# Picking every 32nd row by matmul in the first two edge passes of a graph layer

## What was changed

In the first two passes, too, the windows of a pass now go two at a time (12 pairs in each pass, and one window over), and the 32nd step's row is picked by matmul as in the last windows; the third pass is as it was. The matmuls of the projections are put between the chunks of the picking. The two PSUM banks that this needs (4 and 5) come out of the ring, which has 4 rows there, not 8.

```diff
@@ -57,6 +57,10 @@
 PASS = PAIRS + 1
 TWOS = (WIN - 3 * PASS) // 2
 TWO0 = WIN - 2 * TWOS
+
+B_TWOS = PAIRS // 2
+D_SLOT = 2 * (B_TWOS + 1)
+assert PAIRS == 2 * B_TWOS
 UNITS = 2 * PASS
 
 
@@ -179,7 +183,9 @@
         chosen = AUX[:, T + U:T + U + 2 * OC * P].rearrange("p (b i e) -> p b i e", b=2, e=P)
         n0 = T + U + 2 * OC * P
         node_f, row_index, row_weight = AUX[:, n0:n0 + NT], AUX[:, n0 + NT:n0 + NT + 1], AUX[:, n0 + NT + 1:n0 + NT + 2]
-        assert n0 + NT + 2 <= o
+        n0 += NT + 2
+        index_diag = AUX[:, n0:n0 + P]
+        assert n0 + P <= o
         con = AUX[:, o:o + T]
         neg = AUX[:, o + T:o + 2 * T]
         o += 2 * T
@@ -292,9 +298,10 @@
 
 
         def pair_slots(banks):
-            return [bank[banks[s // 2]][:, s % 2 * 2 * BF:(s % 2 + 1) * 2 * BF] for s in range(PR)]
-
-        pairs_early, pairs_late = pair_slots((0, 6, 4, 5)), pair_slots((0, 6, 3, 7))
+            return [bank[banks[s // 2]][:, s % 2 * 2 * BF:(s % 2 + 1) * 2 * BF] for s in range(2 * len(banks))]
+
+        pairs_early, pairs_late = pair_slots((0, 6)), pair_slots((0, 6, 3, 7))
+        early_banks, late_banks = (4, 5), (1, 2)
 
         tbl, xtd, Wd, e_d = scratch["tbl"], scratch["xtd"], (scratch["maxes"], scratch["sums"]), scratch["ends"]
         tbl_p = tbl.rearrange("(i p) f -> p i f", p=P)
@@ -603,11 +610,17 @@
                     pool.indirect_dma_start(out=ring[:, u, 0:RW], out_offset=None, in_=tbl[:, :],
                                             in_offset=bass.IndirectOffsetOnAxis(ap=iw[:, u:u + 1], axis=0)).then_inc(row_gathered[u], 16)
 
-            with pool.Fori(0, TWO0) as w:
+            def twos(n, w0):
+                with pool.Fori(0, n) as i:
+                    window(i * 2 + w0)
+                    window(i * 2 + (w0 + 1), U - 1)
+
+            for ps in range(2):
+                twos(B_TWOS, ps * PASS)
+                window(ps * PASS + PAIRS)
+            with pool.Fori(2 * PASS, TWO0) as w:
                 window(w)
-            with pool.Fori(0, TWOS) as i:
-                window(i * 2 + TWO0)
-                window(i * 2 + (TWO0 + 1), U - 1)
+            twos(TWOS, TWO0)
 
             pool.wait_ge(indices_copied, 2 * WIN + 2)
             for h in range(2):
@@ -703,24 +716,25 @@
             act.wait_ge(root_wanted, 4)
             act.activation(bnt[:, :, :].rearrange("p a b -> p (a b)"), bns[:, :, :].rearrange("p a b -> p (a b)"), ACT.Sqrt).then_inc(root_made, 1)
 
-            def window(w, hook, pair, last_slot=None, chosen_i=None):
+            def window(w, hook, pair, last_slot, chosen_i=None, banks=None):
+                pr = len(pair)
                 for u in range(U):
                     if u % 2 == 0:
-                        act.wait_ge(max_stepped, w * U + (U + u + 2 - PR))
-                        act.wait_ge(sums_stepped, w * U + (U + u + 2 - PR))
+                        act.wait_ge(max_stepped, w * U + (U + u + 2 - pr))
+                        act.wait_ge(sums_stepped, w * U + (U + u + 2 - pr))
                         act.sem_inc(waits_carried, 1)
                     row, weight = ring[:, u, 0:BF], ring[:, u, BF:BF + 1]
                     if u == U - 1 and chosen_i is not None:
-                        row, weight = bank[2][:, 0:BF], row_weight
+                        row, weight = bank[banks[1]][:, 0:BF], row_weight
                         act.wait_ge(chosen_used, chosen_i * OCH + (OCH + 2))
-                        act.activation(weight, bank[2][:, BF:BF + 1], ACT.Copy).then_inc(row_weight_made, 1)
+                        act.activation(weight, bank[banks[1]][:, BF:BF + 1], ACT.Copy).then_inc(row_weight_made, 1)
                         act.wait_ge(row_weight_made, chosen_i * 2 + 2)
-                    elif u == U - 1 and last_slot is not None:
+                    elif u == U - 1:
                         act.wait_ge(row_gathered[u], last_slot * 16 + 16)
                     else:
                         act.wait_ge(row_gathered[u], w * 16 + 16)
-                    act.activation(pair[u % PR][:, 0:BF], row, ACT.Copy)
-                    act.activation(pair[u % PR][:, BF:2 * BF], row, ACT.Copy, scale=weight).then_inc(row_weighted, 1)
+                    act.activation(pair[u % pr][:, 0:BF], row, ACT.Copy)
+                    act.activation(pair[u % pr][:, BF:2 * BF], row, ACT.Copy, scale=weight).then_inc(row_weighted, 1)
                     if u % HW == HW - 1:
                         h = u // HW
                         act.copy(iw[:, h * HW:(h + 1) * HW], idx_all[:, bass.ds(w * U + U + h * HW, HW)]).then_inc(indices_copied, 1)
@@ -760,34 +774,43 @@
                     act.activation(nrm[:, 2:2 + m], nrm[:, 0:m], ACT.Sqrt).then_inc(mix_norm_made, 1)
 
 
-            with act.Fori(0, PASS) as w:
-                window(w, None, pairs_early)
+            def spread_index(w, k, u):
+                if u == 0:
+                    act.copy(row_index, idx_all[:, bass.ds(w * U + (2 * U - 1), 1)]).then_inc(row_weight_made, 1)
+                    act.wait_ge(row_weight_made, k * 2 + 1)
+                    act.activation(index_diag, ident[:, :], ACT.Copy, scale=row_index).then_inc(diagonal_made, 1)
+
+            def twos(n, w0, k0, slot0, hook, pair, banks):
+
+                with act.Fori(0, n) as i:
+                    def first(u):
+                        spread_index(i * 2 + w0, i + k0, u)
+                        if hook:
+                            hook(i * 2, u)
+                    window(i * 2 + w0, first, pair, i + slot0)
+                    window(i * 2 + (w0 + 1), (lambda u: hook(i * 2 + 1, u)) if hook else None, pair, None, i + k0, banks)
+
+            twos(B_TWOS, 0, 0, 0, None, pairs_early, early_banks)
+            window(PAIRS, None, pairs_early, B_TWOS)
 
             act.wait_ge(memory_exp_made, 1)
             act.activation(mkm[:, 0:MEM], mk[:, 0, :], ACT.Exp, bias=col[:, 8:9]).then_inc(memory_exp_made, 1)
             act.wait_ge(memory_turned, 1)
             act.activation(mT[:, 0:2 * P], bank[3][0:MEM, 0:2 * P], ACT.Copy).then_inc(memory_copied, 1)
-            with act.Fori(0, PAIRS) as i:
-                window(i + PASS, lambda u: pass_c(i * 2 + u // HW, u // HW, u % HW), pairs_early)
-            window(PASS + PAIRS, lambda u: pass_c(NT - 1, 0, u, True) if u < HW else None, pairs_early)
+            twos(B_TWOS, PASS, B_TWOS, B_TWOS + 1, lambda i, u: pass_c(i * 2 + u // HW, u // HW, u % HW), pairs_early, early_banks)
+            window(PASS + PAIRS, lambda u: pass_c(NT - 1, 0, u, True) if u < HW else None, pairs_early, 2 * B_TWOS + 1)
+            act.wait_ge(max_stepped, 2 * PASS * U + U)
+            act.wait_ge(sums_stepped, 2 * PASS * U + U)
             act.wait_ge(context_turned, 1)
             act.activation(diag[:, :], bank[7][:, 256:384], ACT.Copy).then_inc(context_copied, 1)
             act.wait_ge(out_map_biased, 1)
             with act.Fori(0, PAIRS) as i:
-                window(i + 2 * PASS, lambda u: pass_d(i, u), pairs_late)
-            window(2 * PASS + PAIRS, lambda u: pass_d(PAIRS, u, 1), pairs_late)
+                window(i + 2 * PASS, lambda u: pass_d(i, u), pairs_late, i + D_SLOT)
+            window(2 * PASS + PAIRS, lambda u: pass_d(PAIRS, u, 1), pairs_late, PAIRS + D_SLOT)
             with act.Fori(3 * PASS, TWO0) as w:
-                window(w, None, pairs_late)
-
-            def spread_index(i, u):
-                if u == 0:
-                    act.copy(row_index, idx_all[:, bass.ds(i * (2 * U) + (TWO0 * U + 2 * U - 1), 1)]).then_inc(row_weight_made, 1)
-                    act.wait_ge(row_weight_made, i * 2 + 1)
-                    act.activation(diag[:, :], ident[:, :], ACT.Copy, scale=row_index).then_inc(diagonal_made, 1)
-
-            with act.Fori(0, TWOS) as i:
-                window(i * 2 + TWO0, lambda u: spread_index(i, u), pairs_late, last_slot=i + TWO0)
-                window(i * 2 + (TWO0 + 1), None, pairs_late, chosen_i=i)
+                window(w, None, pairs_late, w + (D_SLOT - 2 * PASS))
+
+            twos(TWOS, TWO0, 2 * B_TWOS, TWO0 - PASS * 2 + D_SLOT, None, pairs_late, late_banks)
 
 
             def h_out(n, b, w=P):
@@ -1004,14 +1027,36 @@
                         mm = pe.matmul(bank[to + h][:, 0:c1 - c0], xl[:, h, k, :], wc[:, k, c0:c1], start=(k == 0), stop=(k == KD - 1))
                 mm.then_inc(tile_projected, inc)
 
+            def choose(w, k, banks, hook=None):
+
+                pe.wait_ge(diagonal_made, k + 2)
+                pe.matmul(bank[banks[0]][:, 0:P], ones[:, :], index_diag, start=True, stop=True).then_inc(index_row_made, 1)
+                pe.wait_ge(row_weighted, w * U + U)
+                for c in range(OCH):
+                    if hook:
+                        hook(c)
+                    pe.wait_ge(chosen_made, k * OCH + (c + 1))
+                    for n in range(c * OC, min((c + 1) * OC, NT)):
```

(111 more changed lines are left out.)

## The computation

```python
bases = node @ W_bases                                  # (6250, 128)
sym_w = dinv[src] * dinv[dst]
msg = bases[src]                                        # a row of bases for each edge
agg_sym = segment_sum(msg * sym_w[:, None], dst, n)
agg_sum = segment_sum(msg, dst, n)
agg_max = segment_max(msg, dst, n)
...
h = einsum('nhk,nkf->nhf', weightings, aggregated)      # weightings from node @ W_comb
...
qkv = xn @ w_qkv                                        # attention branch
```

## Baseline

| what | before |
|---|---|
| time, median of 3 runs (lowest to highest) | 3199.23 us (3199.06 to 3201.05) |
| the profiled execution: its own time / its span | 3195.3 us / 3193.4 us |
| busy: TensorE (PE), VectorE (DVE), ScalarE (ACT), GpSimd (POOL) | 1680.1, 2194.7, 1554.3, 1689.7 us |
| mean busy share of the 16 DMA engines' time: gathers / state stores and other queues | 15.3% / 29.9% |
| row gathers on POOL | 1557, 945 ns mean |

### Profiler output for the unedited kernel

How to read it: one execution, slowest core, us unless ns; L and a number is a source line. 1 busy time by engine, 2 the same in 40 slices (tenths; PEclk the granted TensorE clock), 3 DMA queues, 4 the chain that set the end, 5 groups by cost and what they waited for, 6 DMA issues and landing times.

```text
span 3193.4 us, 45388 instructions
## 1 busy us (share of the span) xinstructions
PE 1680.1 (53%) x8799; PEld 1408.7 (44%) x8799; DVE 2194.7 (69%) x5448; ACT 1554.3 (49%) x4997; POOL 1689.7 (53%) x1775
## 2 busy tenths in 40 slices
PE   5211111222222122222225555578789999999998
PEld 4111111111111111111124554467678888888898
DVE  6555565655555577777767777699767776767776
ACT  3344444445555476666754444455644333333443
POOL 6577777777777777777777777676310000000000
PEclk9555555555555555555556666699899999999999
DMA  7566666666666666666666666543200000000000
GB/s 212 170 223 226 223 228 223 224 230 227 224 225 224 218 225 224 225 225 225 220 212 216 223 216 212 206 81 56 66 6 8 7 8 8 8 8 7 14 8 11
DMA packets 177540, 479.11 MB, mean 150 GB/s; under 512 B 41880, under 2 KB 99960, under 8 KB 152600
## 3 DMA queue, kind: packets, MB, share of 16 engines
q1 hardware_dynamic: 113576, 358.07, 29.9%
q0 software_dynamic: 60368, 118.80, 15.3%
q10 hardware_dynamic: 3488, 0.86, 0.1%
HBM read 152.96 MB, written 324.64 MB: 150 GB/s over the span
## 4 chain that ended last, share of the span: by engine, by line
PE 31%; POOL 20%; DMA 20%; issue 15%; ACT 6%; DVE 6%; ACTq 0%; POOLq 0%; DVEq 0%; SPq 0%
DMA R<-scratch_table,iw 19%; POOL R L603 19%; PE bank L1162 17%; PE bank L1178 9%; ACT bank L723 3%; PE bank L1113 3%; DVE AUX L1610 2%; ACT bank L722 2%; POOL R L584 2%; DVE R L1461 1%; DVE R L1458 1%; PE bank L1187 1%; DMA scratch_table<-TB 0%; ACT iw L726 0%; ACT L722 0%
## 5 line engine op out<-in xcount | busy, mean ns | idle before, releaser
L603 POOL DMA_INDIRECT R<-scratch_table,iw x1557 | 1471.0, 945 | 474.5 <-issue 426.0
L1458 DVE SCALAR_TENSOR_TENSOR R<-R,AUX,bank 128x128 f32<-128x128 f32 x1568 | 536.0, 342 | 658.2 <-ACT bank L723 640.5
L722 ACT ACTIVATE bank<-R 128x128 f32<-128x128 f32 x1557 | 423.4, 272 | 826.7 <-DMA R<-scratch_table,iw 819.5
L1461 DVE SCALAR_TENSOR_TENSOR R<-R,AUX,bank 128x256 f32<-128x256 f32 x1568 | 742.0, 473 | 0.0
L1004 PE MATMUL bank<-AUX 128*128 128x224 f32 (+2 forms) x588 | 235.4, 565 | 623.5 <-DVE CB L1476 385.3
L723 ACT ACTIVATE bank<-R 128x128 f32<-128x128 f32 x1557 | 548.6, 352 | 0.0
L858 ACT ACTIVATE TB<-bank,bnb,bns 128x512 f32<-128x512 f32 (+1 forms) x416 | 289.6, 749 | 416.2 <-PE bank L1162 415.8
L1004 PEld LDWEIGHTS bank<-AUX 128*128 128x128 f32 x588 | 161.5, 329 | 682.8 <-issue 439.1
L1092 PE MATMUL bank<-TB,AUX 128*128 128x132 f32 x1078 | 236.1, 400 | 136.1 <-DVE AUX L1578 135.6
L1756 DVE CAST TB_rounded<-TB 128x1024 fp32r<-128x1024 f32 (+1 forms) x208 | 138.7, 667 | 238.0 <-PE bank L1162 152.2
L1092 PEld LDWEIGHTS bank<-TB,AUX 128*128 128x128 f32 x1078 | 213.7, 292 | 159.1 <-DVE AUX L1578 154.6
(11 more groups left out here) (314 smaller groups left out, 2574.6 us busy)
## 6 DMA issues: line engine op xcount, KB each, us to landing
scratch_sums<-R SPq DMA_DIRECT2D x194, 1024.0 KB, 5.3
scratch_maxes<-R SPq DMA_DIRECT2D x194, 512.0 KB, 2.8
R<-scratch_table,iw POOLq DMA_INDIRECT x1557, 2.6
AUX<-scratch_xt SPq DMA_DIRECT2D x147, 128.0 KB
scratch_xt<-AUX SPq DMA_DIRECT2D x49, 128.0 KB
X<-in_x SPq DMA_DIRECT2D x3, 2048.0 KB, 19.3
out_y<-X SPq DMA_DIRECT2D x10, 512.0 KB
AUX<-in_L_ffn_W SPq DMA_DIRECT2D x16, 256.0 KB, 4.7
```

The costliest lines, as they stand in the source:

```text
L603: pool.indirect_dma_start(out=ring[:, u, 0:RW], out_offset=None, in_=tbl[:, :], in_offset=bass.IndirectOffsetOnAxis(ap=iw[:, u:u + 1], axi ...
L722: act.activation(pair[u % PR][:, 0:BF], row, ACT.Copy)
L1458: v.scalar_tensor_tensor(out=stm[:, u, :], in0=stm[:, pv, :], scalar=neg[:, bass.ds(w * U + u, 1)], in1=pair[u % PR][:, 0:BF], op0=ALU.add ...
L1461: v.scalar_tensor_tensor(out=sts[:, u, :].rearrange("p (a b) -> p a b", a=2), in0=sts[:, pv, :].rearrange("p (a b) -> p a b", a=2), scalar ...
```

## Timing with the edit

New time over old: 0.9915, so faster.

| | before | after |
|---|---|---|
| time, median of 4 runs (lowest to highest) | 3199.14 us (3195.94 to 3201.05) | 3170.51 us (3169.8 to 3171.83) |
| ratio, 95% interval | | 0.9915 (0.9902 to 0.9927) |
| span of the profiled execution | 3193.4 us | 3170.1 us |

The account below looks back on a forecast made before the run. The prediction took POOL's gather issue to set the pace in the first two passes: 24 x 1.245 = 29.9 us saved, less 3 us for late picked rows, leaves 27 us. It forecast 3172 us, between 3162 and 3202.

Parts of the forecast that it names:

- The price of a gather: On POOL in the first two passes: 24 gathers taken out at 1.245 us each save 29.9 us, all on its path.
- VectorE's added work: In each pair of windows: 13 comparisons of 648 ns, 8.4 us, raise VectorE from 59% to some 81%, which fits.
- TensorE's added work: In each 38.6 us pair: 98 matmuls, 21 us or some 28 us at 0.50 clock, beside 7 us of projections; fits.
- The term that was too large: 3 us taken off for pairs whose late picked row holds ScalarE's copy of the next indices, which POOL waits for.
- the forecast 27: The net saving in us predicted for the kernel: 29.9 us from POOL's gathers less 3 us for late picked rows.
- The way to the other side: Half-clock TensorE and four slots make every pair's picked row late; 2.3 us each outweighs 1.245 saved, near 3225 us; slower 0.14.

## Looking back

### Why the prediction was right, and what it took off too much

**The main cause.** POOL's queue of row gathers sets the pace from 113 to 2028 of the kernel's 3170 us, and the change takes 24 of 1557 gathers out of it. The stretch from the first gather to the last fell from 1944.2 to 1914.8 us, and the time fell by 28.6 us. With the 24 gathers put back and everything else of the change kept, the kernel took 3196.85 us, 0.9999 of before, and the stretch was 1944.0 us. That the forecast 3172 us was met within 1.5 us is in part luck: what follows the last gather differed by up to 5.6 us between profiled executions.

**The price of a gather.** The forecast took 24 x 1.245 us = 29.9 us, where 1.245 us is the distance of two gathers (944 ns busy and 0.30 us until the next), not their busy time alone; the stretch gave 29.4 us. It is POOL's time that was saved, not transfers: with a fill of SBUF on POOL in place of each saved gather, 1.66 us apiece in the mean and nothing to move by DMA, the stretch grew by 39.3 us over that of the change (24 x 1.66 = 39.8) and the kernel took 3209.91 us. The Trainium skill, GPSIMD Engine Reference, "When to use GPSIMD", says that for a DMA issued there a pair of POOL's own cores generates the descriptors and rings the doorbells. The trace agrees so far that POOL is busy for 944 ns at a gather (the median), while the DMA engines are at 0.66 of their time.

**VectorE's added work.** 13 comparisons for each pair of windows were to take VectorE from 59% to about 81%. It went to 78% (234.60 of 300 us), at 649 ns a comparison, and its idle time before the steps fell from 121.5 to 65.4 us. The work went into waiting time, as forecast.

**TensorE's added work.** 28 us of picking at half clock and 7 us of projections were feared in a pair's 38.6 us. TensorE was busy for 170.65 of 300 us, which is 22 us a pair. Its granted clock had risen from 0.50 to 0.76 on average, and the feared 35 us at 0.50 come to 23 us at 0.76 (estimate). Before, it had sat idle for 235.5 of those 300 us ahead of its projections; with the picking the waits ahead of its matmuls come to some 109 us (75.0 ahead of the picking, 30.9 ahead of the projections, and 3.4 ahead of the index row). The Trainium skill, TensorE: Matmul & The Clock Gate, "Part 1: The HAM clock gate", says that the clock has two states, 1.2 GHz when idle and 2.4 GHz when kept busy. Both levels are in this trace, and within one pair: a chunk of four tiles of the picking took 2.13 us at 482.09 us, where the granted clock was 0.50 (1.2 GHz), and 1.17 us at 492.39 us, where it was 1.00 (2.4 GHz).

**The term that was too large.** The forecast took 3 us off for pairs in which the picked row comes late and holds ScalarE's copy of the next indices, and POOL with it. That step did not happen: ScalarE took every picked row without a wait, POOL's longest wait before a gather is 0.3 us, the usual one, and the gathers lost some 0.5 us (29.9 less 29.4). It is the stretch that shows this and not the time: the measured gain of 28.6 us is certain only to between 23 and 31 us, and both the forecast 27 and the full 29.9 lie within. Lateness of the row alone would not have held POOL either. With the comparisons two steps later ScalarE stood still at the picked row in each of the 24 pairs, 47.0 us in all, and the stretch of the gathers was 1914.3 us. In the pair of this run in which it was closest, the indices were still copied 2.31 us before the gather that first uses them (with the change as it was, 4.08 us in its closest pair), and such a delay fits into that lead.

**The way to the other side.** The forecast's way to a slower kernel needed the picked row, or the ring of four rows, to hold POOL by 2.3 us in each pair. With the ring alone cut to four rows and no picking, ScalarE waits 26.5 us for VectorE in 300 us, in place of waits for rows, and the kernel takes 3197.32 us, 0.9996 of before. From which delay on POOL would wait was not measured; by the lead of 2.31 us, less the 0.3 us that POOL always leaves between gathers, it is some 2 us beyond the two steps (estimate).

### What to carry to other kernels

Where one engine's queue issues at an even distance and its longest wait equals the gap that it always has, price what is taken out of that queue by the distance of two issues, and what is added elsewhere at nothing, as long as the other engines' idle time holds it and no wait reaches that queue; this kernel bore it out to about 0.5 us of 29.9. Idle time moves from one releaser to another before any of it reaches the bottleneck: read the longest wait of the engine that sets the pace, not the waits of the engines that serve it. A gain on one queue is best compared on that queue's first and last start, since the stages behind it can vary between executions: here they took 1136.6 to 1142.2 us, a fifth of the gain.

### What the runs showed of the hardware

A fill of 704 columns on POOL was busy for 0.70 us, but with the wait for its own end the next gather started 0.96 to 1.51 us after it, most often 1.22 us in the first pass and 1.34 us in the second, against 0.30 us after a gather: in the mean it cost 1.66 us of the queue, over twice its busy time.

A gather kept POOL busy for 0.95 us right behind such a fill, as it does in an unbroken row of gathers (median 0.944 us).

The 90 us in which the feed-forward starts were granted clocks of 0.87 to 0.98 in six profiled executions, although the instructions there are the same. What follows the last gather took 1136.6 us at 0.98 and at 0.96, 1137.7 us at 0.96, 1140.4 us at 0.92, 1140.8 us at 0.90 and 1142.2 us at 0.87.
